# One-hots of ranks laid out dense in a graph-transformer layer: one edge's 128 numbers in a row, not sixteen edges interleaved

**Profiler page.** How to read it: one execution, slowest core, us unless ns; L and a number is a source line. 1 busy time by engine, 2 the same in 40 slices (tenths; PEclk the granted TensorE clock), 3 DMA queues, 4 the chain that set the end, 5 groups by cost and what they waited for, 6 DMA issues and landing times.

```text
span 1445.1 us, 34565 instructions
## 1 busy us (share of the span) xinstructions
PE 1313.0 (91%) x9990; PEld 1182.3 (82%) x9990; DVE 1170.8 (81%) x4223; ACT 676.0 (47%) x1458; POOL 623.2 (43%) x726
## 2 busy tenths in 40 slices
PE   0659999999888899999999999999999999985995
PEld 0458888888666799999999999999999999984773
DVE  5959999999698978888888877888888877763773
ACT  1235555555322744444444444444444444432773
POOL 5548888888576502222222222222222222223776
PEclk9979999999989999999999999999999999995997
DMA  9950000000032000000000000000000000043661
GB/s 188 247 136 18 21 21 21 21 18 21 29 102 76 2 1 9 7 7 7 7 7 11 11 7 7 7 7 7 7 7 7 14 7 7 7 107 102 189 177 40
DMA packets 61952, 61.44 MB, mean 43 GB/s; under 512 B 22598, under 2 KB 56350, under 8 KB 61721
## 3 DMA queue, kind: packets, MB, share of 16 engines
q1 hardware_dynamic: 49178, 41.20, 11.7%
q0 software_dynamic: 12736, 19.80, 4.6%
HBM read 30.97 MB, written 34.04 MB: 45 GB/s over the span
## 4 chain that ended last, share of the span: by engine, by line
PE 63%; DVE 22%; issue 9%; DMA 2%; DVEq 1%; POOL 1%; SPq 1%; ACT 0%; POOLq 0%; ACTq 0%
PE ps L875 21%; PE ps L876 20%; PE ps L865 9%; DVE ohr L1092 7%; PE ps L1002 3%; PE ps L1011 3%; DMA y_table<-yz 2%; PE ps L992 2%; PE ps L789 1%; DVE ohs L1219 1%; DVE x_sb L1231 1%; DVE den L1172 1%; DVE oht L1218 1%; DVE nm L1114 1%; DVE kf L1127 1%
## 5 line engine op out<-in xcount | busy, mean ns | idle before, releaser
L875 PE MATMUL ps<-y_hi,cnt_T 128*126 128x258 f32 x2600 | 698.2, 302 | 7.5 <-DVE x_sb L1231 7.5
L876 PE MATMUL ps<-y_lo,cnt_T 128*126 128x256 f32 x2600 | 644.7, 281 | 0.0
L697 ACT CAST cnt_T<-ps 128x512 fp32r<-128x512 f32 x650 | 379.4, 588 | 418.8 <-PE ps L865 415.8
L875 PEld LDWEIGHTS ps<-y_hi,cnt_T 128*126 128x126 f32 x2600 | 488.5, 188 | 16.9 <-DVE x_sb L1231 10.4
L876 PEld LDWEIGHTS ps<-y_lo,cnt_T 128*126 128x126 f32 x2600 | 486.9, 187 | 0.0
L1219 DVE TENSOR_SCALAR ohs<-iota_b,cols 128x256 bf16<-128x256 bf16 x1300 | 389.4, 300 | 0.0
L1218 DVE TENSOR_SCALAR oht<-iota_b,cols 128x128 bf16<-128x128 bf16 x1300 | 338.3, 261 | 7.8 <-PE ps L865 2.0
L865 PE MATMUL ps<-ohs,oht 128*128 128x256 bf16 x1300 | 250.7, 277 | 8.6 <-DVE ohs L1219 7.0
L558 POOL TENSOR_SCALAR fve<-x_sb 125x1 f32<-125x1 f32 x50 | 13.8, 276 | 323.9 <-DVE x_sb L1246 316.2
L460 POOL TENSOR_TENSOR vals<-ohI,vds 128x800 bf16<-128x800 bf16 x52 | 106.4, 2045 | 56.9 <-DVE ohI L1064 48.1
L865 PEld LDWEIGHTS ps<-ohs,oht 128*128 128x128 bf16 x1300 | 79.5, 98 | 39.7 <-DVE ohs L1219 12.9
(11 more groups left out here) (203 smaller groups left out, 2047.9 us busy)
## 6 DMA issues: line engine op xcount, KB each, us to landing
tokens_in<-nobody SPq DMA_DIRECT2D x2, 5200.0 KB, 39.4
xs<-tokens_in SPq DMA_DIRECT2D x40, 260.0 KB, 3.3
y_table<-yz SPq DMA_DIRECT2D x50, 125.0 KB
x_sb<-in_x SPq DMA_DIRECT2D x1, 4928.0 KB
y_raw<-in_w SPq DMA_DIRECT2D x1, 2088.1 KB
y_raw<-in_w SPq DMA_DIRECT2D x1, 2048.0 KB
out<-ys,xs POOLq DMA_INDIRECT x80
y_raw<-y_table,window_ix POOLq DMA_INDIRECT x52, 2.8
```

The costliest lines, as they stand in the source:

```text
L697: act.copy(cnt_T[par][:].rearrange("p t h n -> p (t h n)"), ps[:, par, :]).then_inc(a_cn, 1)
L875: pe.matmul(ps[0:NB + 1, 2 + h, 0:D + 2], w, y_hi[:, g, :], start=(first and t == 0), stop=False)
L876: mm = pe.matmul(ps[0:NB + 1, 2 + h, 0:D], w, y_lo[:, g, :], start=False, stop=(last and t == 1))
```

**Timings so far.**

| what | value |
|---|---|
| time, median of 3 runs | 1443.35 us (1441.61 to 1443.77) |
| profiled execution: its own time, its span | 1447.08 us, 1445.1 us |
| busy share of the span: PE, DVE, ACT, POOL | 91%, 81%, 47%, 43% |
| VectorE, compare that writes `ohr` (L1092), 52 times | 109.6 us busy, 2108 ns mean; shortest, median, longest 1194, 1699, 2680 ns |
| GpSimd, product that writes `vals` (L460), 52 times | 106.4 us busy, 2045 ns mean |
| TensorE, weight loads of `ohr` (L772), 832 times | 84.2 us busy, 149 ns mean |
| TensorE, matmuls on `ohr` (L772), 832 times | 92.5 us busy, 282 ns mean |
| VectorE, scan that writes `pre` (L1072), 52 times | 76.1 us busy, 1463 ns mean |

**Reference program.**

```python
def gnn(x, W1, b1, W2, b2, edge_index):
    dst, nbr = edge_index
    agg = segment_sum(x[nbr], dst, num_segments=n)
    cnt = segment_sum(ones, dst, num_segments=n)
    mean = agg / maximum(cnt, 1.0)[:, None]
    return x @ W1.T + b1 + mean @ W2.T + b2

xn = layernorm(x)
x = x + gnn(xn, ..., stack([src, dst])) + linear_attention(xn)
x = x + experts(layernorm(x))
```

**Patch.** The buffer `ohr` is laid out as [16 edges, 128 ranks] for each partition, where it was [128 ranks, 16 edges]. In the compare, the rank of an edge is repeated along the innermost 128 numbers and the counting row `iota_r` (now 128 numbers, not 2,048) along the edges. In `route` the weights of one edge column are 128 neighbouring numbers, where they were every sixteenth.

```diff
-        iota_r = rt("iota_r", [128, 128 * GC], BF16)
+        iota_r = rt("iota_r", [128, 128], BF16)
...
-        ohr = [rt(f"ohr{k}", [128, 128, GC], BF16) for k in range(2)]
+        ohr = [rt(f"ohr{k}", [128, GC, 128], BF16) for k in range(2)]
...
-            for t, pattern, base, mult in ((iota_b, [[1, 256]], 1, 0), (iota_r, [[1, 128], [0, GC]], 0, 0),
+            for t, pattern, base, mult in ((iota_b, [[1, 256]], 1, 0), (iota_r, [[1, 128]], 0, 0),
...
                 for c in range(GC):
-                    mm = pe.matmul(ps[:, 7, 0:2 * NI], ohr[par][:, :, c], vals[par][:, :, :, c].rearrange("p k i -> p (k i)"),
+                    mm = pe.matmul(ps[:, 7, 0:2 * NI], ohr[par][:, c, :], vals[par][:, :, :, c].rearrange("p k i -> p (k i)"),
                                    start=(c == 0), stop=(c == GC - 1))
...
-                col = rank[:, bass.ds(g * GC, GC)].rearrange("p (a c) -> p a c", a=1).to_broadcast([128, 128, GC])
-                v.tensor_tensor(ohr[par], col, iota_r.rearrange("p (r c) -> p r c", c=GC), ALU.is_equal).then_inc(r_ohr, 1)
+                over_c = [128, GC, 128]
+                col = rank[:, bass.ds(g * GC, GC)].rearrange("p (c a) -> p c a", a=1).to_broadcast(over_c)
+                v.tensor_tensor(ohr[par], col, iota_r.rearrange("p (a r) -> p a r", a=1).to_broadcast(over_c), ALU.is_equal).then_inc(r_ohr, 1)
```

**Predicted.** The prediction took VectorE to bound the routing stage: a longer compare, with waiting, adds likeliest 0.85 us a step, 52 x 0.85 = 44 us, little gained from TensorE, giving 1487 us, 8 times in 10 between 1462 and 1509; slower 0.90.

**Effect.** New time over old: 1.0328, so slower.

The changed kernel takes 1491.07 us (1489.39 to 1491.45) against 1443.24 us for the kernel before in the same comparison: a ratio of 1.0328, 95% interval 1.0309 to 1.0347, or 48 us more. Both kernels have 34,565 instructions.

A forecast was written before the change was run, and what follows sets the result against it.

The forecast's parts named there:

- The longer compare: Routing stage, VectorE: the repeated rank ends the compare's pairing; about 2.15 us undisturbed against 1.19 us, 1.0 us more per step.
- The waiting on GpSimd: VectorE's recorded stretch of about 1 us a step may grow or be partly used up; step grows 0.4 to 1.3 us.
- That all 52 steps pay: Routing stage, first 377 us: each of 52 steps grows by likeliest 0.85 us, 44 us in all.
- What makes the wait: Compare shares something with GpSimd: one beside vals took 2.66 us, its last 1.08 us coming after vals ended.
- TensorE's gain: Routing weight loads: sixteen strided take 1.71 us, a dense one 0.10 us; perhaps 0.8 us a step comes free.
- That this gain counts for little: Routing stage: VectorE stays slower than TensorE, so little of the perhaps 0.8 us a step counts.
- the other side: Compare keeps its pairing and cost; TensorE's shorter loads take up to 0.3 us off each step, about 1432 us; faster 0.07.

**Why the forecast of a slower kernel held, and where its steps missed.**

The kernel was forecast at 1487 us (1462 to 1509) and takes 1491.07 us, against 1443.24 us before. **The main cause is that the compare of ranks lost its pairing**, that is, VectorE no longer handles two numbers at a time. Its rank operand repeats one bf16 number 128 times in the innermost dimension, and with that the shortest compare takes 2.26 us in place of 1.19 us. VectorE sets the pace of the routing loop (99.9% busy between 200 and 300 us), so the 1.07 us comes into each step from the seventh compare on: 46 x 1.07 = 49 us, where the stage's last weight load came 50 us later. With the new compare alone, and the weights read as before, the kernel took 1494.8 us; with dense one-hots and dense weights, but a rank operand in rows of two (filled with a constant), it took 1443.9 us, its compare at 1.19 us.

- **The longer compare: right, and close in size.** The estimate was 1.0 us a step, from 0.98 ns a number on one-at-a-time instructions of the same engine; the shortest time grew by 1.07 us, which is 1.04 ns for each of the 1,024 numbers that had been handled along with another. The Trainium skill, "Vector Engine (DVE) Microarchitecture Reference", section "Performance modes — why throughput varies by op and dtype", tells of 1x for one element read 16 times by a two-source operation on 2-byte operands; the runs here agree, with 128 times and 2.26 us against 1.19 us. The table of that section asks for more than one number in the innermost dimension for the paired mode; a row of two sufficed here, at 1.19 us.
- **The waiting on GpSimd: left open as a range, and it stayed the same.** The forecast put VectorE's held-up time at about 1 us a step and let it grow or be used up by the longer compare, for 0.4 to 1.3 us a step, likeliest 0.85. It was more than that, since the scan is held too, and it stayed: the time above the shortest in compare and scan was 1,377 ns a step before and 1,426 ns after. So nothing of the longer compare was given back, and the 45 steps from the seventh compare on took 1.09 us more each (7.35 against 6.26 us). The likeliest step was 0.24 us too small.
- **That all 52 steps pay: a step that missed the other way.** The forecast multiplied by 52. VectorE's idle time before the seventh compare fell from 14.61 to 9.21 us, so the first six longer compares were hidden: that compare starts at 94.9 us where it started at 95.2 us. 52 steps of 1.09 us would have made 57 us, and 1500 us in all. That 1487 us lies only 4 us under the time is in part luck: too small a step (0.85 for 1.09 us) was multiplied by too many steps (52 for 45). The range, too, is some 2 us lower at both ends than 52 steps of 0.4 to 1.3 us give (1464 to 1511 us).
- **What makes the wait: seen in one row, and now shown.** The forecast read from one step that the compare's last 1.08 us came after GpSimd's product had ended. In the changed kernel each of the 51 compares that began while a GpSimd product or addition ran ended 2.15 us after it. With GpSimd's product cut from 800 to 32 numbers a partition, the changed kernel took 1444.0 us, its compare still 2.26 us at the shortest but 2.52 us in the mean instead of 3.18 us. The Trainium skill, "SBUF — State Buffer", section "Who interferes with whom", says that a VectorE instruction with two SBUF inputs contends with a GpSimd instruction that reads SBUF, for ports that only one of them can hold. The traces agree: the compare and the scan, with both inputs in SBUF, stretch up to 3.75 us and 2.53 us, and the product `prod` with one input in PSUM stays at 552 to 554 ns in the mean.
- **TensorE's gain: the term that was mis-sized.** The forecast gave the dense weights perhaps 0.8 us a step, from one dense load at 0.10 us against sixteen strided ones in 1.71 us. Sixteen times 0.10 us is already 1.6 us, so that comparison promised 0.1 us and nothing like 0.8 us; and the 1.71 us was one of the longest of the 52 groups. Over all groups the sixteen loads went from 1.59 to 1.41 us in the median, 0.18 us won, the median load from 148 to 118 ns.
- **That this gain counts for little: right, and the other side was too hopeful.** The counter-case was a paired compare with dense weights at 1432 us, with up to 0.3 us won a step. A kernel with both took 1443.9 us, and the dense weights alone with the old compare 1440.8 us, a ratio of 0.9984 (0.9968 to 1.0001): TensorE's 99% busy share before did not mean that it set the time.

**What to carry to other kernels.**

Before turning an elementwise operation around to give another engine a contiguous operand, look at the innermost dimension of each input: a 2-byte operand that repeats a single number there took the two-input compare from 0.58 to 1.10 ns a number here, while rows of 16, or of 2, kept the pairing (0.58 ns). If the pairs have to be made first, price the small copy by the wait that it can run into, not by its 148 ns. Here it took 1.17 us in the mean, in the place where GpSimd's product or addition ran, the compare behind it could be held once more, and the kernel with the copies took 1476.5 us where the one without them took 1443.9 us.

Compare the shortest and the mean time of a group of one shape on VectorE and on GpSimd: here the difference was waiting hidden inside "busy" time, 1.4 us of every 6.3 us step of an engine that showed 100% busy. Leaving out most of GpSimd's product, in a kernel that then no longer routes most of the numbers, won back as much (1444.0 us) as the paired compare did.

When a longer instruction is priced by the number of steps, look for a stretch in which its engine sits idle anyway: the steps before it do not pay.

**What the runs showed of the hardware beyond what was expected.**

- Weight loads of 128 bf16 columns in a row of sixteen matmuls with 50 columns each took 118 ns (median) when dense and 148 ns with a step of 16 numbers, and the sixteen of a group 1.41 against 1.59 us (medians of the 52 groups). The matmuls of a group started 92 ns apart with dense weights and 100 ns apart with the step (medians), so the step cost about 9 ns a matmul in the rhythm of the group.
- The granted clock of TensorE, in the stretches of 100 us between 100 and 400 us: 1.00 (all at 2.4 GHz) before, up to the stage's end, where the engine was 99% busy, and 0.91 to 0.93 (a part of the time at 1.2 GHz) after, where it was 89 to 91% busy and its matmuls waited up to 1.4 us for the compare in more than half of the steps. The matmuls of the context group (L808) rose from 284 to 321 ns in the mean. The idle share alone does not set the clock: with the compare changed alone TensorE was 88 to 89% busy at 0.95 to 0.97, and with the ranks copied into pairs 88 to 91% busy at 0.97 to 1.00. No cost in time shows, as VectorE, which set the pace, stayed 99.8 to 99.9% busy, and the kernel with the compare changed alone was no faster at its higher clock.
- A copy on VectorE with one input of 2-byte numbers was held by GpSimd like the two-input instructions were: 148 ns at its shortest and 1,641 ns at its longest, and the 49 copies that began while a GpSimd product or addition ran ended 35 to 45 ns after it. The Trainium skill, "SBUF — State Buffer", section "Who interferes with whom", lists copies that use both ports among what contends; the waiting here agrees, but no run shows that this copy used both.
